# Where the loops of two engines begin, and at which places the even step's bank jobs stand, in a fused attention and FFN kernel

### What does this kernel compute?

```python
def attention(x, qkv_w, proj_w, pe_w):          # 4 heads, key 16, n = 1024 positions
    qkv = conv1x1(x, qkv_w).reshape(b, NUM_HEADS, 2 * KEY_DIM + HEAD_DIM, n)
    q, k, v = jnp.split(qkv, [KEY_DIM, 2 * KEY_DIM], axis=2)
    attn = jax.nn.softmax(jnp.einsum('bhdn,bhdm->bhnm', q, k) * SCALE, axis=-1)
    out = jnp.einsum('bhdj,bhij->bhdi', v, attn).reshape(b, c, h, w)
    out = out + dwconv3x3(v.reshape(b, c, h, w), pe_w)
    return conv1x1(out, proj_w)

def fmffn(x, fc1_w, fc1_b, cw, fc2_w, fc2_b):
    t = jax.nn.gelu(jnp.einsum('bhwc,oc->bhwo', t, fc1_w) + fc1_b, approximate=False)
    ...
    f = jnp.fft.rfft2(t, axes=(3, 4), norm='ortho')      # windows of 4x4
    f = f * jax.lax.complex(cw[..., 0], cw[..., 1])
    t = jnp.fft.irfft2(f, s=(WS, WS), axes=(3, 4), norm='ortho')
    ...
    t = jnp.einsum('bhwo,co->bhwc', t, fc2_w) + fc2_b

y = silu(conv1x1(x, cv1_w))
a, bf = (y[:, :C], y[:, C:])
for i in range(N_BLOCKS):                                # 3 layers
    bf = bf + attention(bf, qkv_w[i], proj_w[i], pe_w[i])
    bf = bf + fmffn(bf, fc1_w[i], fc1_b[i], cw[i], fc2_w[i], fc2_b[i])
```

### What does the change do?

The tables for even steps are changed, those for odd steps are kept:

| job of an even step | places before | places after |
|---|---|---|
| q and k (qk) | 3, 15 | 0, 5 |
| proj | 7, 11 | 10, 12 |
| fc1 | 21, 23, 31, 35, 43, 47 | 29, 30, 36, 38, 47, 48 |
| v | 50, 51 | 50, 50 |
| transposes of v (vt) | 53, 55 | 52, 54 |

The loops of ScalarE and VectorE hold the same work, but begin (and jump back) ahead of place 31 and of place 52 of an odd step; what lies before the first and behind the last turn is written out, and these two loops have 21 turns. The loops of TensorE, GpSimd and the DMA queue's engine begin with an even step as before.

```diff
+ACT_TURN, DVE_TURN = 31, 52
...
-QK_AT = [[(0, 3), (3, 3)], [(0, 3), (2, 3)]]
-PROJ_AT = [[(1, 3), (2, 3)], [(1, 3), (2, 1)]]
+QK_AT = [[(0, 0), (1, 1)], [(0, 3), (2, 3)]]
+PROJ_AT = [[(2, 2), (3, 0)], [(1, 3), (2, 1)]]
 ROWS_AT, INV_AT = [(6, 1), (14, 1)], [(6, 3), (14, 3)]
...
-V_AT = [[(12, 2), (12, 3)], [(12, 2), (13, 2)]]
-V_T_AT = [[(13, 1), (13, 3)], [(15, 0), (15, 2)]]
...
-FC1_AT = [[(5, 1), (5, 3), (7, 3), (8, 3), (10, 3), (11, 3)],
+V_AT = [[(12, 2), (12, 2)], [(12, 2), (13, 2)]]
+V_T_AT = [[(13, 0), (13, 2)], [(15, 0), (15, 2)]]
...
+FC1_AT = [[(7, 1), (7, 2), (9, 0), (9, 2), (11, 3), (12, 0)],
           [(7, 0), (7, 1), (10, 0), (10, 3), (11, 0), (11, 2)]]
...
-    def run(eng, step, leave=None):
+    def run(eng, step, leave=None, turn=0):
...
-        with eng.Fori(1, PAIRS - 1) as q:
-            step(2 * q, q, 0, True, True, True, True, True)
-            step(2 * q + 1, q, 1, True, True, True, True, True)
+        if turn:
+
+            step(2, 1, 0, True, True, True, True, True)
+            step(3, 1, 1, True, True, True, True, True, hi=turn)
+            with eng.Fori(1, PAIRS - 2) as q:
+                step(2 * q + 1, q, 1, True, True, True, True, True, lo=turn)
+                step(2 * q + 2, q + 1, 0, True, True, True, True, True)
+                step(2 * q + 3, q + 1, 1, True, True, True, True, True, hi=turn)
+            q = PAIRS - 2
+            step(2 * q + 1, q, 1, True, True, True, True, True, lo=turn)
+        else:
+            with eng.Fori(1, PAIRS - 1) as q:
+                step(2 * q, q, 0, True, True, True, True, True)
+                step(2 * q + 1, q, 1, True, True, True, True, True)
...
-            def step(j, q, s, attn, post, prep, early, ffn):
+            def step(j, q, s, attn, post, prep, early, ffn, lo=0, hi=CHUNKS * HEADS):
                 for c in range(CHUNKS):
                     hf, m = divmod(c, NT)
                     for h in range(HEADS):
+                        if not lo <= HEADS * c + h < hi:
+                            continue
...
-            run(act, step, leave)
+            run(act, step, leave, turn=ACT_TURN)
...
-            run(dve, step, leave)
+            run(dve, step, leave, turn=DVE_TURN)
```

### What did one profiled run look like?

One profiled execution on the slowest core, in us unless ns is written; L12 is line 12 of the kernel. 1 busy time (PEld: TensorE's weight loads), 2 busy tenths in 40 slices (PEclk: granted clock), 3 DMA queues, 4 the chain that ended last, 5 costly groups with the idle time before them and its releaser, 6 DMA issues.

```text
span 4947.6 us, 70526 instructions
## 1 busy us (share of the span) xinstructions
PE 4194.0 (85%) x17522; PEld 1494.0 (30%) x17522; DVE 3821.2 (77%) x4911; ACT 3719.8 (75%) x6655; POOL 2379.4 (48%) x3621
## 2 busy tenths in 40 slices
PE   3798788888898888889889888988988888898887
PEld 1233222332232233223323322322332332233234
DVE  7895487878888887887888788787878878787732
ACT  1221398888888888888888888888888888888842
POOL 6300005436544743654574365456437445643754
PEclk9898799999999999999999999999999999999988
DMA  5324323112121211222122121211312121121135
GB/s 208 138 116 176 92 48 65 34 28 43 27 46 27 39 35 25 48 52 40 33 35 38 24 46 27 40 33 32 67 26 46 27 39 33 25 46 26 21 143 201
DMA packets 128912, 283.50 MB, mean 57 GB/s; under 512 B 31088, under 2 KB 37744, under 8 KB 121712
## 3 DMA queue, kind: packets, MB, share of 16 engines
q1 hardware_dynamic: 128624, 280.95, 23.6%
HBM read 189.76 MB, written 91.10 MB: 57 GB/s over the span
## 4 chain that ended last, share of the span: by engine, by line
PE 39%; issue 19%; DVE 16%; ACT 10%; POOL 3%; DVEq 1%; ACTq 1%; DMA 0%; POOLq 0%; SPq 0%
PE pv_ps L1501 9%; PE bank L1469 8%; PE max_ps L1516 8%; PE s_ps L1487 7%; DVE neg_max L1270 6%; ACT max_ps L1203 5%; ACT prob L1193 3%; DVE att L1308 2%; PE bank L1451 2%; PE bank L1423 2%; DVE hid L1351 1%; PE bank L1443 1%; ACT hid L1180 1%; POOL z L1098 1%; DVE max_rest L1278 1%
## 5 line engine op out<-in xcount | busy, mean ns | idle before, releaser
L1270 DVE TENSOR_REDUCE neg_max<-max_ps 128x1 f32<-128x1024 f32 x1536 | 1868.4, 1217 | 449.2 <-PE max_ps L1516 401.4
L1193 ACT ACTIVATE prob<-s_ps 128x512 f32<-128x512 f32 x3072 | 1761.2, 614 | 527.9 <-PE s_ps L1487 480.4
L1203 ACT ACTIVATE max_ps<-max_ps,neg_max 128x1024 f32<-128x1024 f32 x1536 | 1696.1, 1104 | 86.0 <-DVE neg_max L1270 84.1
L1487 PE MATMUL s_ps<-q_st,k_st 99*128 99x512 bf16 x3072 | 1219.3, 401 | 111.1 <-ACT prob L1193 101.2
L1516 PE MATMUL max_ps<-k_st,q_st 96*128 96x512 bf16 x3072 | 981.2, 403 | 237.5 <-ACT max_ps L1203 210.4
L1501 PE MATMUL pv_ps<-prob,v_t 128*32 128x512 f32 x6144 | 877.4, 645 | 1.0 <-ACT prob L1193 1.0
L1098 POOL TENSOR_TENSOR z<-tmp 128x256 f32<-128x256 f32 x144 | 101.0, 727 | 1453.0 <-DVE tmp L1359 1451.2
L1487 PEld LDWEIGHTS s_ps<-q_st,k_st 99*128 99x128 bf16 x3072 | 302.4, 99 | 1145.8 <-ACT prob L1193 890.9
L1046 POOL TENSOR_TENSOR tmp<-hid 128x512 f32<-128x512 f32 (+1 forms) x288 | 324.6, 1180 | 592.1 <-ACT hid L1180 577.7
L1308 DVE SCALAR_TENSOR_TENSOR att<-v,w_pe,att 128x496 f32<-128x496 f32 (+3 forms) x768 | 592.0, 771 | 0.1
L1469 PE MATMUL bank<-z,w_fc 128*128 128x256 f32 (+3 forms) x2304 | 516.4, 359 | 46.9 <-DVE v L1336 24.8
(11 more groups left out here) (125 smaller groups left out, 3842.4 us busy)
## 6 DMA issues: line engine op xcount, KB each, us to landing
parts_scratch<-parts SPq DMA_DIRECT2D x48, 768.0 KB, 3.6
q_st<-parts_scratch SPq DMA_DIRECT2D x288, 128.0 KB, 6.8
k_st<-parts_scratch SPq DMA_DIRECT2D x288, 128.0 KB, 7.2
xa<-in_x SPq DMA_DIRECT2D x32, 1024.0 KB, 7.8
norm<-inv_scratch SPq DMA_DIRECT2D x384, 64.0 KB, 2.0
x_scratch<-xa SPq DMA_DIRECT2D x16, 1024.0 KB, 4.1
x<-x_scratch SPq DMA_DIRECT2D x12, 1024.0 KB, 5.5
fc_freq_scratch<-fc_f SPq DMA_DIRECT2D x3, 3072.0 KB, 9.8
```

The lines of the kernel that those rows point to most:

```text
L1193: nc.scalar.activation(prob[c % 2][:, h, :], s_ps[i % 2][:], ACT.Exp).then_inc(prob_ready, 1)
L1203: nc.scalar.activation(max_ps[unit % 2][:], max_ps[unit % 2][:], ACT.Exp, bias=neg_max[:, odd, unit:unit + 1], accum_out=row_sum[:, odd, u ...
L1270: nc.vector.tensor_reduce(neg_max[:, odd, unit:unit + 1], max_ps[unit % 2][:], op=ALU.max, axis=AX.X, negate=True).then_inc(max_ready, 1)
L1487: nc.tensor.matmul(s_ps[i % 2][:], k_st[u][0:KS, h, P * m:P * m + P], q_st[u][0:KS, h, HALF * hf:HALF * hf + HALF], start=True, stop=True) ...
```

### What were the times without the change?

| | us |
|---|---|
| median of 3 runs | 4956.64 (4952.65 to 4961.54) |
| profiled execution, its own time | 4949.37 |
| span of the profiled execution | 4947.6 |
| TensorE busy (share of the span) | 4194.0 (85%) |
| VectorE busy | 3821.2 (77%) |
| ScalarE busy | 3719.8 (75%) |
| GpSimd busy | 2379.4 (48%) |
| granted TensorE clock, mean | 0.934 |

### What was expected?

No engine bounds the layers throughout; VectorE, ScalarE and TensorE set the pace in turn. Loops 0.2 us plus tables 1.6 us give 1.8 us a turn, times 22 is 40 us: from 4956.6 to 4917 us, range 4860 to 4968.

### Faster or slower?

New time over old: 1.0023, so close to no change.

| | before | after |
|---|---|---|
| median, us | 4956.75 (20 runs, 4950.2 to 4971.5) | 4969.14 (20 runs, 4958.4 to 4990.3) |
| ratio, 95% interval | | 1.0023 (1.0015 to 1.0032) |
| span of the profiled execution | 4947.6 | 4962.9 |
| TensorE, VectorE, ScalarE busy, us | 4194.0, 3821.2, 3719.8 | 4164.2, 3844.5, 3736.8 |
| granted clock, mean | 0.934 | 0.949 |

The change made the kernel slower by 0.23%, 12 us; 4917 us had been forecast. Busy times moved by less than 1%: TensorE's fell by 30 us while its granted clock rose, VectorE's and ScalarE's grew by 23 and 17. Where the loss lies is read from the waits.

A forecast was written before the change was run, and what follows sets the result against it.

The forecast's parts named there:

- The jump at place 52: VectorE's stop behind the 5.76 us wait: about 1 us of slack, so about 0.8 us a turn stays on the path.
- What leaving the boundary gives: At the loop's jump VectorE and ScalarE stand still together, 1.94 and 1.98 us; a turn loses some 2.0 us.
- ScalarE's loop at place 31: Odd step: ScalarE already waited 0.54 us for scores there; 1.0 us of its stop put on the path.
- Moved apart, each stops but the other runs on: VectorE's and ScalarE's jumps, together at the boundary, are separated; each engine still stops while the other continues.
- The two loops together: Both moved loops alone: 2.0 us freed less 1.8 us exposed gives 0.2 us a turn.
- The strongest way to slower: Both stops wholly exposed, 2.0 us a turn more, and late fc1 copies delay GELU: 4979 us; slower given 0.20.
- The job tables: Even step: second q and k split and one fc1 copy leave the full stretch; gain counted as 1.6 us a turn.
- The full stretch: Even step, places 14 to 31: VectorE busy 24.83 of 25.00 us; its load there falls by some 4 us.
- The feared wait of the GELU: Even step, place 49: fc1's last two jobs crowd against the GELU, which may wait about a microsecond.

### Why was the prediction wrong: the jump stood behind the long wait and not in it?

The main cause of the measured loss is the place of VectorE's loop jump. The jump keeps VectorE's sequencer from its next instruction for 2.8 us. The change moved it from the boundary between two pairs of steps to place 52 of the odd step, right behind the read of the last fc2 product, for which VectorE had waited 5.76 us, so that little was queued on the engine to cover it. VectorE idled 2.47 us there in each turn, and ScalarE 1.53 us for the maximum that came late. With this loop begun one place earlier, at 51, so that the jump ran inside the 5.76 us, the kernel took 4913.8 us and not 4969.1. These 55 us (51 in the profiled executions) are 2.5 to 2.8 us for each of the 20 jumps back, the whole idle time. With ScalarE's loop left at the boundary the same step of one place was worth 54 us.

**The jump at place 52.** The prediction saw that the jump comes behind the wait and not in it, and then gave only 0.8 us of it to the path, since the next maximum had 1 us of slack before ScalarE wanted it. This is the step that failed. Measured were 55 us, 2.5 us for each of the 22 turns that the prediction counted, three times as much. The slack of one tile hid less than was thought: with the jump at 52 and not at 51, places 48 to 55 of the odd step took 15.9 us and not 14.4. Then came a part for which the prediction had no term. The last eight places took 9.8 us and not 8.9. Some 0.5 us more than with the jump at 51 are spent at full granted clock too (9.3 us in the six turns that kept it). The rest goes with the clock, which was below 1.00 there in 14 of 20 turns (10.0 us) and with the jump at 51 in none of them: TensorE, held up in the eight places ahead (13.1 us busy of 15.9, against 13.1 of 14.4), then ran part of its work at the lower of its two levels. The even step behind gave 0.3 us back. Which buffer or copy passed the delay on was not tried. The missing 1.7 us, over 22 turns, are 38 of the 52 us by which the forecast was off.

**What leaving the boundary gives.** The prediction had 2.0 us a turn, from the idle time of both engines there. With the new tables and ScalarE's loop at 31, moving VectorE's stop from the boundary into the wait at 51 gained 1.9 us for each of its 21 jumps (4952.7 to 4913.8), but 0.9 with ScalarE's loop left at the boundary (4933.3 to 4913.9). In the trace of the kernel before, the odd step's last eight places took 10.8 us on average and 8.8 in the one turn whose branches fall through. So 2.0 us was about right with both gone, and half of it was not to be had while ScalarE's stop stayed.

**ScalarE's loop at place 31.** The prediction put 1.0 us of its stop on the path. The trace shows an idle time of 1.20 us at place 31, and the moved loop costs 19 us, 0.9 us a turn, with VectorE's at the boundary. It gains nothing in any pair of runs (from the boundary, then from 31): 4933.3 and 4952.7 us with VectorE's loop at the boundary, 4913.9 and 4913.8 with it at 51, 4968.1 and 4969.1 with it at 52. "Moved apart, each stops but the other runs on" thus has no gain behind it by itself: where the two stops overlap, the shorter one is nearly free, and parting them makes it cost. The gain came only from a place where the stop met a wait.

**The two loops together.** The prediction's net for them was a gain of 0.2 us a turn. The moved loops alone, with the old tables, lost 35 us (4992.3), 1.6 us a turn. The strongest way to slower that it named, two-deep buffers hide little, was right in kind for VectorE's stop. Its time, 4979 us, also had a loss in the tables, which there was not.

**The job tables.** The prediction gave them 1.6 us a turn. Alone they took 4933.3 us, a gain of 24 us or 1.1 us a turn, so the term was too large by half a microsecond, 11 us in all. Its mechanism did not give even that. The full stretch, from place 14 of an even step to the close of the half, did get shorter, on average from 24.75 to 21.77 us, and VectorE's busy time in it fell by 3.0 us and not by the 4 that were forecast; but the stretch ahead of it grew by 2.8 us, so that the two kept 0.2. One reason is that the moved operations became no cheaper: the last one of the second split took 0.86 us on average before and 1.49 with the tables alone; GpSimd is at work at the old place (24.2 of 25.0 us) and at the new (19.3 of 20.1). What the tables gained came mostly from places 40 to 47, which the prediction did not name: without the fc1 job at 43 they took 8.2 us and not 9.3, TensorE's busy time fell from 9.1 to 7.2 us, and its granted clock rose from 0.85 to 1.00. How much of this is the job and how much the clock was not tried. The feared wait of the GELU for the late fc1 copies did not appear: places 48 to 55 of the even step took 16.6 us before and 16.7 with the tables alone.

The sum then reads: 24 us gained by the tables and 36 lost by the loops (4933.3 to 4969.1), 12 us slower. Of the 52 us between forecast and result, the jump at 52 makes 38 and the tables 11.

### What carries over to other kernels?

A loop's jump back stopped the sequencers of VectorE and ScalarE for 2.4 to 3.1 us in every kernel here, so look for its place in order of issue: it should stand just ahead of an instruction that waits long for another engine, never just behind it. The idle time before an instruction cannot hide what is issued after it. Where several engines jump together their stops overlap; before parting them, price each stop at its new place, and give a stop right behind a long wait its full length. Look at the granted clock behind a new stop too, and average over all turns before reading a gain from one.

### What did the runs show of the hardware?

The jump costs engines very different times: from the branch to the sequencer's next record 2.4 to 3.1 us on VectorE and ScalarE (medians, in every kernel here), 0.27 us on TensorE and 0.25 on GpSimd. It is the jump taken that costs: at the last turn of the kernel before, where the branch falls through, ScalarE's next record comes 0.15 us behind it, and neither ScalarE nor VectorE is idle. The branch's own record is 0.06 us (VectorE). The Trainium skill (Advanced Engine Details and Errata, Control Flow Timing) gives about 108 ns for a compare-and-branch; the records show the same order for the branch, but the next instruction comes 2.8 us later, and that is the time a kernel pays. Why the two engines need it and the other two do not, no run here tells.

A stop on another engine can cost TensorE its clock. With VectorE's jump at place 51 the granted clock at the last eight places of the odd step was 1.00 in all 20 turns with a jump, and with the jump at 52 below 1.00 in 14 of 20; the level fell to 0.5 (1.2 and not 2.4 GHz), for 3.4 us in one of these turns, after eight places in which TensorE was busy for 13.1 us of 15.9 and not of 14.4.

VectorE's operations from SBUF to SBUF can stretch while GpSimd runs. The same 128x16 subtraction, and a copy out of PSUM, in the kernel before, with the stretches they lie in (POOL is the fifth busy time):

```profile
2566.80:2588.50 21.70, 14.48 (x61) 4.16 (x61) 12.47 (x18) 18.42 (x30) 19.86 (x37) 0.84 0.01 2
2607.10:2633.90 26.80, 24.73 (x124) 11.15 (x124) 20.17 (x32) 20.04 (x39) 0.00 (x0) 1.00 0.11 38
...
2579.91 0.91 DVE L1278 TENSOR_TENSOR max_rest<-neg_max,max_parts 128x16 f32<-128x16 f32 x1
2581.64 0.68 DVE L1339 COPY v_t<-bank 128x512 f32<-128x512 f32 x1
2619.75 0.18 DVE L1278 TENSOR_TENSOR max_rest<-neg_max,max_parts 128x16 f32<-128x16 f32 x1
2621.43 0.68 DVE L1359 COPY tmp<-bank 128x512 f32<-128x512 f32 x1
```

0.18 us with GpSimd idle, 0.91 with it at work; the copies from PSUM take 0.68 in both. Over the layers of this kernel the subtraction took 0.17 to 0.18 us all 25 times that GpSimd was idle, and a median of 0.59 in the 68 times that it worked. The Trainium skill (SBUF — State Buffer, Who interferes with whom) says that a VectorE instruction with two SBUF inputs contends with a GpSimd instruction that reads SBUF; by that rule the subtraction should stretch, and the trace agrees.
